# Pairwise bilinear products on one Trainium2 core: the loads of x issued by SyncE, in the queue of the stores

**Trace summary.** The page is one execution under the profiler, slowest core; times in us unless marked ns, Lnnn a source line. Parts: engine busy times, 40 slices in busy tenths (PEclk is TensorE's granted clock), DMA queues, the critical chain, the costliest instruction groups (busy, mean ns, idle before and its releaser), DMA issues.

```text
span 778.5 us, 11271 instructions
## 1 busy us (share of the span) xinstructions
PE 730.3 (94%) x3648; PEld 450.9 (58%) x3648; DVE 666.5 (86%) x960; ACT 52.4 (7%) x65; POOL 0.7 (0%) x6
## 2 busy tenths in 40 slices
PE   6999999999999999999999999999999999999991
PEld 4666666666565555565555655555555556556560
DVE  3999999998989888889889898888988988988991
ACT  1000000000000000000000000000000000000000
POOL 0000000000000000000000000000000000000000
PEclk9999999999999999999999999999999999999996
DMA  9999999999999999999999999999999999999995
GB/s 365 411 425 427 427 426 422 421 424 426 420 418 418 419 430 418 421 422 420 420 426 419 417 415 408 416 417 405 403 406 406 423 405 404 403 412 419 411 406 213
DMA packets 37883, 319.46 MB, mean 410 GB/s; under 512 B 4208, under 2 KB 4208, under 8 KB 13168
## 3 DMA queue, kind: packets, MB, share of 16 engines
q1 hardware_dynamic: 33696, 296.50, 91.7%
q10 hardware_dynamic: 4176, 22.81, 7.2%
HBM read 29.88 MB, written 289.41 MB: 410 GB/s over the span
## 4 chain that ended last, share of the span: by engine, by line
DMA 58%; PE 23%; DVE 12%; issue 5%; DVEq 0%; SPq 0%; ACT 0%
DMA out_dram<-out_sb 57%; PE slot L243 21%; DVE out_sb L313 12%; PE slot L227 2%; DMA x_sb<-x_dram 1%; DVEq L309 0%; SPq L182 0%; ACT xt_sb L196 0%; DVEq L107 0%
## 5 line engine op out<-in xcount | busy, mean ns | idle before, releaser
L313 DVE TENSOR_TENSOR out_sb<-slot,x_sb 128x640 f32<-128x640 f32 (+8 forms) x960 | 666.5, 763 | 96.3 <-PE slot L243 65.7
L243 PE MATMUL slot<-w_sb,xt_sb 64*128 64x320 f32 (+7 forms) x3264 | 681.9, 484 | 25.9 <-DVE out_sb L313 21.2
L243 PEld LDWEIGHTS slot<-w_sb,xt_sb 64*128 64x128 f32 x3264 | 409.6, 186 | 267.4 <-DVE out_sb L313 190.9
L196 ACT COPY xt_sb<-slot 128x768 f32<-128x768 f32 x64 | 51.2, 799 | 684.9 <-PE slot L227 656.8
L227 PEld LDWEIGHTS slot<-identity,x_sb 128*128 128x128 f32 x384 | 41.3, 142 | 44.0 <-DVE out_sb L313 23.3
L227 PE MATMUL slot<-identity,x_sb 128*128 128x128 f32 x384 | 56.6, 284 | 6.2 <-DMA x_sb<-x_dram 6.2
L196 ACT ACT_TABLE_LOAD x1 | 1.3, 1283 | 1.2 <-PEq L332 1.2
L218 POOL TENSOR_SCALAR_AFFINE_SELECT identity<-identity 128x128 f32<-128x128 f32 x1 | 0.3, 294 | 0.2 <-POOL identity L216 0.2
L216 POOL MEMSET identity<- 128x128 f32 x1 | 0.2, 206 | 0.3 <-POOLq L332 0.3
L332 POOL MEMSET const-bfloat16-1.0<- 128x1 bf16 x1 | 0.1, 102 | 0.0
L332 POOL MEMSET const-uint8-127<- 128x1 uint8 x1 | 0.1, 102 | 0.0
## 6 DMA issues: line engine op xcount, KB each, us to landing
out_dram<-out_sb SPq DMA_DIRECT2D x64, 1440.0 KB, 19.1
out_dram<-out_sb SPq DMA_DIRECT2D x32, 1472.0 KB, 20.1
out_dram<-out_sb SPq DMA_DIRECT2D x32, 1312.0 KB, 19.3
out_dram<-out_sb SPq DMA_DIRECT2D x32, 1184.0 KB, 20.2
out_dram<-out_sb SPq DMA_DIRECT2D x32, 1056.0 KB, 21.0
out_dram<-out_sb SPq DMA_DIRECT2D x32, 928.0 KB, 20.6
x_sb<-x_dram ACTq DMA_DIRECT2D x29, 768.0 KB, 10.6
x_sb<-x_dram SPq DMA_DIRECT2D x2, 768.0 KB, 15.4
```

What stands on the lines that cost most here:

```text
L196: nc.scalar.copy(xt_sb[s % 2][:, k0:k1].rearrange("p k b -> p (k b)"), slots[slot][:, 0:(k1 - k0) * P]).then_inc(xt_ready, 1)
L243: return nc.tensor.matmul(slots[slot][:, at * E:(at + jn) * E], xt_sb[s % 2][rows, i // 2, :], w_sb[rows, col * E:(col + jn) * E], start=T ...
L313: nc.vector.tensor_tensor(out_sb[:, o:o + jn * E], slots[slot][:, at:at + jn * E], x_tile[:, xj:xj + jn * E], ALU.mult).then_inc(scaled, 1)
```

**Starting point.**

- time, median of 3 runs: 776.88 us (776.79 to 778.16)
- the profiled execution: its own time; span: 781.54 us; 778.5 us
- busy: PE; DVE; ACT: 730.3 (94%); 666.5 (86%); 52.4 (7%) us
- packets of q1, as share of 16 DMA engines' span: 296.50 MB, 91.7%
- packets of q10: 22.81 MB, 7.2%
- moved in all: 319.46 MB, 410 GB/s

**Reference program.**

```python
r_x: (4096, 24, 64) float32      W: (276, 64, 64) float32
i_idx, j_idx = pairs of itertools.combinations(range(24), 2)
xi = x[:, i_idx, :]
xj = x[:, j_idx, :]
return jnp.einsum('bpe,pef->bpf', xi, W) * xj      # (4096, 276, 64)
```

**Change tried.** SyncE issues the load of tile s+3 of x, ahead of the stores of tile s, and ScalarE issues none. The wait of ScalarE on `scaled` falls away; SyncE has already waited for that value ahead of its last store of the tile before. The load of tile 3 now stands behind SyncE's loads of W and x instead of beside them.

```diff
-            def load_x(tile):
-                sp.dma_start(x_sb[tile][:], x_tiles[tile]).then_inc(x_loaded[tile], 16)
+            def load_x(c, s):
+                sp.dma_start(x_sb[s % X_BUFFERS][:], x_tiles[number(c, s)]).then_inc(x_loaded[s % X_BUFFERS], 16)
 
             load_x0(0)
             load_w(0)
@@
-            load_x(1)
+            load_x(0, 1)
             load_w(4)
             load_w(5)
-            load_x(2)
+            load_x(0, 2)
 
             def store(c, s, first, left):
                 tile = number(c, s)
+                if left >= 3:
+
+                    load_x(c, s + 3)
                 for n, (i0, i1) in enumerate(CHUNKS):
                     sp.wait_ge(scaled, tile * PRODUCTS + chunk_end[n])
...
         @block.scalar
         def _(act):
-            def load_x(c, s):
-                act.dma_start(x_sb[s % X_BUFFERS][:], x_tiles[number(c, s)]).then_inc(x_loaded[s % X_BUFFERS], 16)
-
...
             def tile_program(c, s, first, left):
                 tile = number(c, s)
-                if left >= 3:
-                    if not first:
-
-                        act.wait_ge(scaled, tile * PRODUCTS)
-                    load_x(c, s + 3)
                 for kind, n, taken in plan(first, left == 0):
```

**Forecast.** The prediction took the DMA engines to bound the kernel. Each tile gains 0.47 and loses 0.9 us: 29 x 0.43 = about 12 us slower, 789 us, shaded to 786 us, range 769 to 797.

**After the run.** Slower: a run takes 0.52% more time than it did.

The changed kernel took 781.37 us (median of 6 runs, 780.19 to 782.29) against 776.84 us (6 runs, 776.67 to 778.53): a ratio of 1.0052, 95% interval 1.0039 to 1.0066. It is 4.5 us slower.

The account below looks back on a forecast made before the run.

Parts of the forecast that it names:

- the term for what a load in line costs: SyncE's store queue: each load in line pays the start's fall in rate once, 0.9 us a tile.
- The term for the gain: Middle tiles: the rate dip beside a load, 408 against 428 GB/s, goes away, gaining 0.47 us for each tile.
- What bounds the kernel: Middle of the run: DMA engines bound it, share 1.01 or above, a store in flight 20.1 of every 23.8 us.
- what lies off the path: ScalarE's freed issue and wait; a load waits behind some 20 us of stores, but no transpose should wait for it.
- The rival: Store queue: loads in line pass at full rate, saving about 13.6 us, giving 763 us; chance of faster 0.27.

**Why the prediction missed in size.**

**The main cause.** The changed kernel is 4.5 us slower because, in its first dozen tiles, DMA engines that pass a load of x in the line of stores lose time, and the kernel ends with the last of the 16 engines. An engine's part of a transfer raises a semaphore when it lands, so each transfer has 16 landings, and the last of them tells where the last engine is. The last landing of the first chunk moves 291.5 us from tile 0 to tile 12 with the change and 285.6 us without (290.7 us in a second execution of the change); 1.6 us comes back by tile 20, and from tile 20 to 28 both kernels take 189.9 us. With 0.4 us gained at the start the sum is the 3.8 us by which the traced spans differ. The early loss goes with the loads: with the first 13 of them in the line and the rest beside the stores, tiles 0 to 12 took 291.1 us; with the first 13 beside the stores and the rest in the line, 285.2 us.

**What is lost, and by whom.** The last engine's time from the landing of one transfer to that of the next, in the changed kernel (us; chunks 1 to 4 are the tile's first four stores):

```
            load   load + chunk 1   chunk 2   chunk 3   chunk 4
tile 4      2.76        6.20         3.13      2.82      2.54
tile 6      3.23        6.66         3.11      2.83      2.53
tile 9      3.01        6.44         3.12      2.83      2.53
tile 13     1.85        5.27         3.13      2.83      2.54
tile 24     1.83        5.48         3.24      2.91      2.65
kernel before, tile 24 (chunk 1 alone 3.63)  3.29
```

Up to tile 13 the last engine stores a chunk 2 in 3.13 us; from tile 15 on, and in the kernel before from tile 2 on, the last engine takes 3.2 to 3.3. That is read as two different engines; the landings carry no engine's number. One engine is slow even at stores alone: 21.75 us for a tile of stores without a load, where the engine ahead of it takes 21.1. It is slow only while the others work: in the last tile, where it ends alone, it takes 3.48 and 3.40 us for the last two chunks, against 3.60 and 3.56 in the tile before, and an ordinary engine takes 3.50 and 3.43. The slow engine is last in the kernel before. In the early tiles of the change an ordinary engine, which loses 0.8 to 1.4 us at each load and some tenths at the store ahead of it, falls behind even the slow one; when its loss ends, the slow one becomes last again, which gives back the 1.6 us. The slow engine's own share of the loss is what remains, 4 us. That it lost this much before tile 15 follows from its being last in both kernels from then on and from the sums above; its landings in tiles 2 to 12 were not read singly, so this part is inferred. The loss is not at the load's own rows alone: with the first 13 loads in line, the load mostly took the last engine 1.85 to 2.1 us, and the store ahead of it 4.5 us instead of 3.5 in six of twelve tiles.

**The step that failed: the term for what a load in line costs was mis-sized.** The prediction took one fall of the rate at the start of the kernel, where the queue passes from its first loads to stores (0.9 us), as the price of every load: 29 x 0.9 us. Measured, the price is not constant: against the kernel before, the changed one lost 5.9 us over tiles 1 to 12, which is an estimated 0.5 us a load (5.9/12), and nothing over tiles 20 to 28. The last engine takes 2.6 to 3.2 us for the load in nine of the first dozen tiles, but 1.83 us in tiles 17 to 28, the time it takes when nothing slows it. With only the loads of tiles 16 to 31 in the line the kernel took 778.1 against 777.0 us (ratio 1.0006, interval 0.9991 to 1.0020).

**The term for the gain was wrong in kind.** The prediction took the dip of the mean rate beside a load (408 against 428 GB/s, 0.47 us a tile) as time that a single queue saves. Nothing is saved: late in the kernel the last engine takes 23.75 us a tile with the loads in line and 23.75 us with the loads beside the stores, and the dip is still there (422 and 406 GB/s in the changed kernel). The forecast of 0.9 - 0.47 = 0.43 us for each of 29 tiles had two terms that miss; that their difference had the right sign is luck, as neither is what the prediction took it for; and the size, 9 to 12 us, was two to nearly three times too large.

**What bounds the kernel was right, but coarse.** The DMA engines do set the time, at a share of 1.00 or more in the middle of the run. But the sum of bytes over 16 engines is not the time: for the last 8 us one engine works alone (share 0.06, 27 GB/s). A rate averaged over 16 engines can fall without cost to the last one, and the last one can lose where the average hardly shows it.

**Right: what lies off the path.** The later landing of the loads (21.0 us after issue instead of 10.6) held nobody up: TensorE waited for x once, 4.1 us at the very start. That a load ahead of a tile's first store costs the time by holding up VectorE is not borne out either: with the load moved behind the tile's fourth chunk the kernel took 787.4 us, not less.

**The rival, that loads in line pass at full rate and save 13.6 us,** did not come true; no variant with loads in the line was faster than the kernel before. The Trainium skill, page "DMA: Bandwidth & Descriptors", section "Rules for kernel authors", says that spreading transfers over the issuing engines doesn't help bandwidth, since they share the same 16 DMA engines, and only saves issue time. By that rule the change would have cost nothing on the DMA side. These runs agree only in part: steady tiles are equal in both kernels (189.9 us for eight), but putting all transfers in one queue cost 0.5%, and 1.6% with the load in the middle of the tile. Here the measurement decides.

**What stays open.** Why an engine loses where a load and stores meet in the line in the first dozen tiles, and not from tile 17 on, was not found. Meanwhile the lag (last less first landing of one transfer) grows from 1 to 14 us and then stays, but whether that is the reason is not shown. With the loads in line only from tile 16 on, the tiles that bring them in (13 to 17) took 24.04 to 24.37 us and the later ones 23.7 us. Contention with the other engines' stores was not tried by itself. It is not a law for all tiles either: with the loads in line up to tile 15 and beside the stores from there, the kernel took 791.8 us, of which the traced, fastest execution (784.4 us) lost part in tiles 25 to 28, with no load in the line. So half of the change cost three times what the whole did (15 against 4.5 us), and that is not explained; with the load behind the fourth chunk there was a second loss in tiles 24 to 28, at a lag of 12 to 14 us.

**To carry to other kernels.**

Where transfers run on 16 DMA engines at full share, read the landings one by one: here the last engine set the time, and the mean rate and the busy share hid it. A cost seen once, at a change of phase, is not the price of each later case; look at the same event in several stages, or put half of the change in place, before multiplying. Moving small loads into a saturated line of stores saved nothing here and cost between nothing that can be told (0.06%) and 2%, depending on where and when they entered.

**What the runs showed of the hardware.**

- One of the 16 DMA engines is about 3% slower than the others while they work: 21.75 us against 21.1 for a tile of stores (552 KB an engine), in the last three tiles of the five traces in which it is last at the end. At the end of the kernel, alone or nearly so, it is as fast as they are: 3.48 to 3.49 us for the sixth chunk of the last tile and 3.40 to 3.41 for the seventh, against 3.60 to 3.64 and 3.50 to 3.56 in the two tiles before. In the kernel before it falls behind by some 0.6 us a tile until it is 13 us late (14.4 us in the changed kernel); then the first landings of a tile come at its pace too, 23.7 us instead of 23.0 to 23.5.
- A load of 48 KB an engine took 1.83 us in the line when nothing disturbed it, from one landing to the next; by the difference of whole tiles with and without a load (23.75 - 21.75) it cost 2.0 us, in the line and beside the stores alike.
- With the load in a queue of its own, an engine takes rows of the two queues by turns: in the second trace of the kernel before, of 2,844 rows of a load whose follower the start times settle, 2,836 were followed by a row or by the semaphore's write of the store, and none by another row of a load.
- The pace of one and the same kernel is not fixed: in one execution of the kernel before, tiles 20 to 28 took 192.5 us, in another 189.9.
